# Absolute maxima of the context moved from the first to the second stage of a cross attention, and block loads asked for ahead of stores

### Which function is being tuned?

```python
q = (query @ Wq + bq).reshape(B, Nq, H, D).transpose(0, 2, 1, 3)
k = (key_value @ Wk + bk).reshape(B, Nkv, H, D).transpose(0, 2, 1, 3)
v = (key_value @ Wv + bv).reshape(B, Nkv, H, D).transpose(0, 2, 1, 3)
attn = jnp.einsum('bhqd,bhkd->bhqk', q, k) * scale
attn = jnp.clip(attn, -CLAMP, CLAMP)
attn = jax.nn.softmax(attn, axis=-1)
attn = jnp.where(jnp.any(jnp.isnan(attn)), jnp.asarray(1.0 / Nkv, attn.dtype), attn)
x = jnp.einsum('bhqk,bhkd->bqhd', attn, v).reshape(B, Nq, Cq)
```

### What was edited?

The absolute maxima are no longer taken in the first stage. SyncE loads each half block a second time in the second stage, into one of two buffers (`dabs`), behind the keys and values of the same turn, and waits for the maximum of two turns back. VectorE takes one maximum after the fourth clamp of each group of seven. The probabilities have four buffers instead of seven, which makes room for `dabs`. In the first stage of both 16-wide cross attentions the load of block b+2 is asked for before the store of block b.

```diff
-        absmax = area(24576, 2, BLOCKS)
+        absmax = area(24576, 2 * BLOCKS)
...
-        PR = 7
+        PR = 4
         P16 = area(3072, PR, 1024)
+        dabs = area(7168, 2, BK)
+        abs_in = [sem(f"absmax_block_loaded{i}") for i in range(2)]
...
+        TURN = KEYS_RING * PER_BLOCK
...
                 if not first:
                     sp.wait_ge(split_ready["lo"], b + (b0 - 1))
-                    if i == 0:
-                        sp.wait_ge(abs_done, b * 2 - 2)
...
             with sp.Fori(0, BLOCKS // 2 - 1) as k:
                 for u in range(2):
+                    load(k * 2 + (2 + u), u, False)
                     store(k * 2 + u, u)
-                    load(k * 2 + (2 + u), u, False)
...
                 sp.dma_start(VS[:, r, :], Vd[b, half, :, :]).then_inc(kv_in[r], 16)
+                if i == 0:
+                    if s >= 2:
+                        sp.wait_ge(abs_done, s - 1)
+                    sp.dma_start(dabs[:, s % 2, :], d["ctxT1" if half == 0 else "ctxR"][:, b * BK:b * BK + BK]
+                                 ).then_inc(abs_in[s % 2], 16)
...
-            def take_abs(b, u):
-                dve.wait_ge(block_in[u], (b - u) * 16 + 32)
-                for k, src in enumerate((d1, d2)):
-                    nc.vector.tensor_reduce(absmax[:, k, bass.ds(b, 1)], src[:, u, :], AX, ALU.max,
-                                            apply_absolute_value=True).then_inc(abs_done, 1)
...
-                    if ahead is not None and i == 0 and j == 12:
-                        take_abs(ahead, u)
-            if i == 0:
-                take_abs(0, 0)
-                take_abs(1, 1)
...
-                    tile_slots(dve, TILES, 4 * PR, (clamp, 0))
+
+                    def take_abs(s, u):
+                        dve.wait_ge(abs_in[u], (s - u) * 8 + 16)
+                        nc.vector.tensor_reduce(absmax[:, bass.ds(s, 1)], dabs[:, u, :], AX, ALU.max,
+                                                apply_absolute_value=True).then_inc(abs_done, 1)
+
+                    def turn(n, tiles):
+                        for k in range(tiles):
+                            clamp(n * TURN + k, k)
+                            if k % PER_BLOCK == 3:
+                                s = k // PER_BLOCK
+                                take_abs(n * KEYS_RING + (s + half * BLOCKS), s % 2)
+                    with dve.Fori(0, TILES // TURN) as n:
+                        turn(n, TURN)
+                    turn(TILES // TURN, TILES % TURN)
+                dve.wait_ge(abs_done, 2 * BLOCKS)
+                S.link(nc.vector.tensor_reduce(cabs[:, 0:1], absmax, AX, ALU.max))
```

More of the change, by code:

```diff
@@ L412, in probs @@
                                          ).then_inc(p16_done, 1)
-                tile_slots(act, TILES, 4 * PR, (probs, 0))
+                tile_slots(act, TILES, TURN, (probs, 0))
         def x16_pe(S, l):
@@ L484, in scores @@
                 def scores(t, k):
-                    s, n = half * BLOCKS + k // PR, slice(k % PR * 128, k % PR * 128 + 128)
+                    s, n = half * BLOCKS + k // PER_BLOCK, slice(k % PER_BLOCK * 128, k % PER_BLOCK * 128 + 128)
                     u = (s + 1) % KEYS_RING
-                    if k % PR == 0:
+                    if k % PER_BLOCK == 0:
                         pe.wait_ge(kv_in[s % KEYS_RING], (t - k) * 4 + (112 * (s // KEYS_RING + 1) + 16 + 800 * i))
@@ L500, in gather @@
                         c = 32 * (j % 4)
-                        a = k % PR * 136 + j * 17
+                        a = k % PER_BLOCK * 136 + j * 17
                         last = nc.tensor.matmul(ps[c:c + 17, 4 + half, j // 4 * 128:j // 4 * 128 + 128],
-                                                VS[:, (half * BLOCKS + k // PR) % KEYS_RING, a:a + 17], P16[:, k % PR, j * 128:j * 128 + 128],
+                                                VS[:, (half * BLOCKS + k // PER_BLOCK) % KEYS_RING, a:a + 17], P16[:, k % PR, j * 128:j * 128 + 128],
                                                 start=False, stop=False, skip_group_check=True)
@@ L507, in x16_pe @@
                                  skip_group_check=True)
-                tile_slots(pe, TILES, 4 * PR, (scores, 2), (gather, 0))
+                tile_slots(pe, TILES, TURN, (scores, 2), (gather, 0))
             S.eng.wait_ge(*S.at("dve", "UT"))
@@ L566, in k_low, with block @@
                                         ALU.subtract).then_inc(kl_done, 1)
-            def take_abs(b, u):
-                dve.wait_ge(block_in[u], (b - u) * 16 + 32)
-                for k, src in enumerate((d1, d2)):
-                    nc.vector.tensor_reduce(absmax[:, k, bass.ds(b, 1)], src[:, u, :], AX, ALU.max,
-                                            apply_absolute_value=True).then_inc(abs_done, 1)
-            def block(b, u, more, ahead=None):
+            def block(b, u, more):
                 for j in range(16):
@@ L587, in x16_dve @@
                 for u in range(2):
-                    block(k * 2 + u, u, True, k * 2 + (2 + u))
+                    block(k * 2 + u, u, True)
             block(BLOCKS - 2, 0, True)
@@ L593, in x16_dve @@
             if i == 0:
-                dve.wait_ge(abs_done, 2 * BLOCKS)
-                S.link(nc.vector.tensor_reduce(cabs[:, 0:1], absmax.rearrange("p k b -> p (k b)"), AX, ALU.max))
                 S.link(nc.vector.tensor_scalar(runmax[:, :], runmax[:, :], LOW - 1.0e4, 1.0e4 - HIGH, ALU.max, ALU.min))
```

### What did one profiled run look like?

The page is one execution under the profiler, slowest core; times in us unless marked ns, Lnnn a source line. Parts: engine busy times, 40 slices in busy tenths (PEclk is TensorE's granted clock), DMA queues, the critical chain, the costliest instruction groups (busy, mean ns, idle before and its releaser), DMA issues.

```text
span 3421.1 us, 57369 instructions
## 1 busy us (share of the span) xinstructions
PE 2656.2 (78%) x21228; PEld 1612.0 (47%) x21228; DVE 1852.0 (54%) x2369; ACT 1476.0 (43%) x1954; POOL 482.9 (14%) x346
## 2 busy tenths in 40 slices
PE   5777998557768950288799999999983888899546
PEld 3332555541226630133377776777763344455324
DVE  7999664447763446599832322222225899200453
ACT  2222985018876600011166666666630333698000
POOL 1110000000000005200033333333310221000000
PEclk8998998565589965599999999999985999899778
DMA  3445774244200024311122222222202444775232
GB/s 139 132 132 156 143 148 101 92 165 121 81 4 0 0 85 126 102 37 44 40 73 69 73 70 69 70 72 70 73 22 98 132 150 135 162 149 109 77 86 88
DMA packets 199502, 316.13 MB, mean 92 GB/s; under 512 B 49412, under 2 KB 146904, under 8 KB 198120
## 3 DMA queue, kind: packets, MB, share of 16 engines
q1 hardware_dynamic: 194280, 297.91, 31.6%
q0 software_dynamic: 5120, 16.78, 1.7%
HBM read 261.51 MB, written 53.12 MB: 92 GB/s over the span
## 4 chain that ended last, share of the span: by engine, by line
PE 56%; DVE 25%; issue 9%; ACT 4%; DMA 2%; POOL 2%; DVEq 1%; SPq 0%; ACTq 0%; POOLq 0%
PE ps L205 25%; PE ps L830 11%; DVE big L556 7%; PE ps L502 6%; PE ps L493 6%; DVE newmax L907 4%; PE ps L456 2%; DVE big L565 1%; PE ps L1443 1%; POOL big L1834 1%; PE ps L194 1%; ACT big L1317 1%; PE ps L1115 1%; DMA big<-in_ctxT 1%; PE ps L2080 1%
## 5 line engine op out<-in xcount | busy, mean ns | idle before, releaser
L205 PE MATMUL ps<-big 128*128 128x512 f16 (+8 forms) x3708 | 753.5, 351 | 61.6 <-POOL big L650 42.0
L929 DVE TENSOR_TENSOR big<-big 128x1024 f16<-128x1024 f32 x196 | 240.2, 1226 | 587.6 <-ACT big L749 587.6
L205 PEld LDWEIGHTS ps<-big 128*128 128x128 f16 (+3 forms) x3708 | 381.1, 111 | 339.1 <-issue 53.0
L556 DVE TENSOR_REDUCE big<-ps 128x896 f32 (+1 forms) x448 | 462.0, 1083 | 14.0 <-PE ps L456 11.7
L830 PE MATMUL ps<-big 128*128 128x193 f16 x4704 | 424.4, 246 | 0.0
L830 PEld LDWEIGHTS ps<-big 128*128 128x128 f16 x4704 | 398.1, 97 | 46.8 <-DVE big L929 0.5
L411 ACT ACTIVATE big<-ps 128x1024 f32<-128x1024 f32 x392 | 400.4, 1024 | 37.9 <-PE ps L493 8.9
L953 POOL TENSOR_TENSOR big<-big 128x578 f16<-128x578 f32 x196 | 289.4, 1478 | 806.8 <-ACT big L755 806.8
L456 PE MATMUL ps<-big 128*128 128x448 f16 x896 | 255.9, 370 | 101.9 <-DVE big L556 96.3
L748 ACT ACTIVATE big<-ps 128x1024 f16<-128x1024 f32 x196 | 200.6, 1023 | 305.8 <-PE ps L205 305.8
L205 PE MATMUL ps<-big,weights_even 128*128 (+5 forms) x620 | 223.1, 465 | 114.3 <-ACT big L1289 48.8
(11 more groups left out here) (389 smaller groups left out, 2744.7 us busy)
## 6 DMA issues: line engine op xcount, KB each, us to landing
big<-in_ctx_tiles SPq DMA_DIRECT2D x196, 289.0 KB, 2.8
big<-keys_split SPq DMA_DIRECT2D x336, 112.0 KB
values<-big SPq DMA_DIRECT2D x28, 952.0 KB, 6.8
big<-values SPq DMA_DIRECT2D x56, 476.0 KB
keys_split<-big SPq DMA_DIRECT2D x56, 448.0 KB, 3.4
big<-in_ctxT SPq DMA_DIRECT2D x84, 224.0 KB
big<-in_l0f_w SPq DMA_DIRECT2D x16, 1024.0 KB, 7.7
big<-in_ctxT SPq DMA_DIRECT2D x28, 448.0 KB, 7.1
```

The lines of the kernel that those rows point to most:

```text
L205: last = nc.tensor.matmul(out, a, b, start=(i == 0), stop=(i == len(pairs) - 1))
L556: nc.vector.tensor_reduce(maxes[:, bass.ds(b * 2 + j // 8, 1), 2 * (j % 8):2 * (j % 8) + 2].rearrange("p o h -> p (o h)"), ps[:, j % 2 * 2 ...
L929: nc.vector.tensor_tensor(Pl[:, u, :], P[:, u, :], Ph[:, u, :], ALU.subtract).then_inc(lo_done, 1)
```

### How fast was the old version?

| | before |
|---|---|
| time, median of 3 | 3432.78 us (3426.76 to 3443.47) |
| profiled execution | 3422.89 us, span 3421.1 us |
| TensorE busy | 2656.2 us (78%) |
| VectorE busy | 1852.0 us (54%) |
| ScalarE busy | 1476.0 us (43%) |
| GpSimd busy | 482.9 us (14%) |
| granted TensorE clock, mean | 0.873 of full speed |

### What was expected?

The prediction took VectorE to pace the first stage and TensorE to be nearly full in the second (48.56 of 50 us). It summed -23 + 9 = -14 us to 3418 us, range 3404 to 3432.

### What happened to the run time?

The edit hardly moved the run time (-0.37%).

| | before | after |
|---|---|---|
| median | 3426.62 us (20 runs, 3420.5 to 3443.47) | 3417.78 us (20 runs, 3403.48 to 3427.55) |
| ratio | 1 | 0.9963, 95% interval 0.995 to 0.9977 |
| profiled span | 3421.1 us | 3416.4 us |
| TensorE clock, mean | 0.873 | 0.871 |

The ratio stands for 12.7 us less (0.37%), the interval for 8 to 17 us. One correction to the text ahead: the largest absolute value of the context does not go into the decision on the `isnan` branch. It is the scale by which the second layer's cross attention rounds the context. No number depended on that.

The account below looks back on a forecast made before the run.

Parts of the forecast that it names:

- First stage: First 16-wide cross attention, first stage: 24 loop reductions costing 24.8 us leave VectorE's path, less 2 us for gaps: -23 us.
- new gaps: First stage's loop: 2 us allowed for new small gaps, as nothing else was expected to step in early.
- The four reductions of the first two blocks: First stage, blocks 0 and 1: these reductions (4.1 us) were probably free already, while the first block still climbs through other engines.
- Order of loads and stores: First stage: loads asked for earlier feed ScalarE, which is far from full, and bring nothing to speak of.
- Second stage: Reductions of 1.03 us between clamps delay the next by 0.6 to 0.7 us; about 0.3 us mostly lost 28 times: +9 us.
- the slack of the gather: Second stage: TensorE's gather started about 0.35 us after the clamp it needs had ended.
- The transfers: Second stage: added block loads, 12.8 MB in all, raise the DMA share from 0.72 to some 0.9, with no wait expected.
- The way to a slower kernel that was named: Second stage: late keys and values, 1.3 us per block, +36 us, 3455 us; chance 0.07 for slower by over 0.5%.
- Four probability buffers: Second stage: four instead of seven do not bind, since scores run only two tiles ahead.

### Why was the prediction right, and where its terms were off?

**The main cause.** VectorE paces the first stage of the first cross attention; 24 reductions of 1.08 us were taken out of its loop there and the stage fell from 289.5 to 265.2 us. With 24 such reductions put back and nothing else, it took 287.2 us. The same reductions in the second stage cost 5.1 us there, because TensorE paces it and VectorE has room.

**First stage, forecast -23 us, measured -24.3 us.** The forecast was 24.8 us of work in the loop less 2 us for new gaps. The loop itself, from the first maximum of a set to the maximum over all blocks, fell from 280.9 to 257.9 us, by 23.0 us. The difference to 24.8 us was not in gaps, though: VectorE's idle time in the loop rose by only 0.3 us (3.8 to 4.1 us), while its busy time fell by 23.3 us (277.1 to 253.8). Neighbouring instructions of VectorE overlap in the profile: a pair of the reductions began at 106.82 us and the next instruction at 108.80, so a pair is worth 1.98 us and the twelve pairs 23.8 us, most of the way to the measured fall. The other 1.3 us of the 24.3 lie ahead of the loop, where none of the 24 reductions were: from the first key remainder to the first set maximum it took 8.6 us before and 7.3 us after, with a granted TensorE clock of 0.81 and 0.96 in this stretch. With the 24 reductions put back it took 7.1 us, so this part does not come from them. The four reductions of the first two blocks were called free already, and they were: VectorE waited 5.81 us for its first key remainder before and 9.98 us after, 4.17 us more, just what the four had taken (4.1 us).

**Order of loads and stores, forecast nothing, measured nothing.** With the old order put back the changed kernel's first stage took 265.1 us (265.2); with the new order alone the kernel before took 289.4 us (289.5).

**Second stage, forecast +9 us, measured +5.1 us from the reductions: the mis-sized term.** The step was that each reduction between two clamps makes the next clamp late, that TensorE's gather cannot hide the last 0.3 us of it, and that this is lost 28 times. The mechanism holds: with the reductions cut to 8 columns the stage was 5.1 us shorter, and with the full reductions in quarters behind four clamps 4.9 us shorter. The size was too large: 5.1 / 28 = 0.18 us each. The estimate had the clamp 0.6 to 0.7 us late and the slack of the gather at 0.35 us. In the trace after, the clamp behind a reduction starts 1.60 us after the clamp ahead of it (335.13 and 336.73) instead of 1.10, so it is 0.5 us late, as it starts while the reduction is still ending. Less 0.35 us of slack this leaves 0.15 us, and the gathers are 1.30 us apart instead of 1.10, a delay of 0.20 us.

**The transfers, forecast a DMA share of 0.9 and no wait, measured 0.82 to 0.90 and no wait.** A reduction that begins at 343.66 us has its load asked for at 328.63 us, 15 us ahead. With only two of the 28 added loads the second stage took 227.2 us, as with all of them (227.1 us). The way to a slower kernel that was named, keys and values arriving late, did not open.

**Four probability buffers, forecast not to bind.** They did not: with the reductions cut to 8 columns and four buffers, TensorE is busy 50.00 of 50 us in the second stage, as before.

**What the forecast did not have: the clock, +2.7 us.** TensorE is busy for about a third of the time while VectorE prepares the maxima for the second stage. Windows of the kernel before: stretch, length, busy time of PE, PEld, DVE, ACT and POOL, then the granted clock, the DMA share and GB/s. Behind them is a row of the timeline, four matmuls of the scores:

```profile
331.00:341.00 10.00, 3.50 (x8) 1.49 (x8) 6.21 (x8) 1.77 (x3) 0.00 (x0) 0.50 1.04 215
341.00:345.00 4.00, 2.55 (x15) 1.39 (x14) 0.37 (x1) 2.09 (x3) 0.00 (x0) 0.90 0.99 192
345.00:350.00 5.00, 4.81 (x90) 2.85 (x92) 3.25 (x6) 4.53 (x6) 0.00 (x0) 1.00 0.12 35
```
```profile
344.58 0.61 PE L493 MATMUL ps<-big 98*128 98x256 f16 x4 [0.68 <-ACT big L411]
```

The same stretch of the kernel after, and again four matmuls of the scores:

```profile
308.00:318.00 10.00, 3.61 (x8) 1.50 (x8) 6.13 (x7) 1.77 (x3) 0.00 (x0) 0.50 1.03 207
318.00:323.00 5.00, 3.97 (x12) 1.84 (x12) 0.20 (x1) 1.84 (x3) 0.00 (x0) 0.50 0.48 110
323.00:327.50 4.50, 4.50 (x52) 2.23 (x54) 2.48 (x4) 2.79 (x4) 0.00 (x0) 0.57 0.00 0
```
```profile
322.83 1.04 PE L499 MATMUL ps<-big 98*128 98x256 f16 x4 [0.26 <-ACT big L417]
```

The preparation and the load on TensorE are alike (3.50 and 3.61 of 10 us at 0.50, the lower level of 1.2 GHz). Before, the clock was at 2.4 GHz for the first scores. After, it still was at 1.2 GHz, and four matmuls of the scores took 1.04 us twice, at 322.83 and 324.78 us, instead of 0.61. What this costs is seen from the run with the 24 reductions put back, whose stage ended at about its old time and whose clock was 1.00 from 340 to 350 us: up to the first exponential it took 12.2 us against 13.5 in the changed kernel, and the second stage 225.7 us against 227.1, so 1.3 and 1.4 us. (Against the kernel before the first of them shows as 1.1 us and the second as 1.7 us, 222.0 us with next to no reductions against 220.3. The maximum over all collected absolute maxima, some 0.2 us, has moved from the one stretch to the other.) All five kernels whose first exponential came at 321 to 323 us have 13.5 or 13.6 us up to it, all three where it came at 342 to 344 us 12.2 to 12.4 us.

The Trainium skill, "TensorE: Matmul & The Clock Gate", section "What's actually happening", says that the gate's observation runs freely and does not start anew with a kernel, so that the moment of the rise varies, by 500 ns to either side, with where the first matmul falls. The trace agrees that it varies, but by more: the first matmul behind TensorE's pause came at 337.50 us before, and from 341.93 us on, 4.4 us later, matmuls ran at the higher clock; after, it came at 314.39 us, and they did so only from about 326.7 us on, some 12.3 us later. The matmuls ahead of the scores were the same. That the moment alone decides is argued and not shown, as no run moved the stage and nothing else.

**The sum.** -24.3 us in the first stage, +1.1 us up to the first exponential and +6.8 us in the second stage make -16.4 us, and the later start of the layer's work, +1.4 us, makes -15.0 us at the end of the second stage. The forecast was -14 us; the ratio of the whole time gives -12.7 us (8 to 17 us). Behind the first stage 7.9 us were lost, 5.1 to the reductions and 2.7 to the clock, where 9 us were forecast, all for the reductions: the near hit owes something to a term that was too large by 3.9 us and a missing one of 2.7 us, which went against each other.

That the time forecast, 3418 us, meets the measured median of 3417.78 us is luck. It was reckoned from the first three runs of the kernel before (median 3432.78 us), and over 20 runs that kernel has 3426.62 us. From there -14 us gives 3412.6 us, 5 us below the measured median. The two medians themselves are only 8.8 us apart.

**Why the pair of profiles shows only 4.7 us.** Behind the first layer's cross attention no change of the kernel moved a mark steadily, but the rest of the network took 2838.6 us before and 2849.0 us after (span less the time at which the layer's result is added, 582.5 and 567.4 us). This does not follow the change: the kernel before with the new order alone has 2849.2 us there, and the changed kernel with two added loads 2838.9 us. Of the 10 us, 3.3 lie between 651.8 and 727.4 us of the kernel before (75.6 us against 78.9, with a granted clock of 0.82 against 0.78), 3.3 between there and 1232.6 us (505.3 against 508.5 us, 0.75 against 0.74), and 3.4 behind the fourth layer's cross attention. The last are seen at the very end, before and after:

```profile
3400.69 5.20 PE L205 MATMUL ps<-big,weights_odd 128*128 128x128 f32 x32 [0.58 <-DVE big L2178]
...
3408.00 3.72 PE L205 MATMUL ps<-weights_odd,big 128*128 128x256 f32 x16 [2.12 <-DVE big L2181]
```
```profile
3392.68 6.79 PE L205 MATMUL ps<-big,weights_odd 128*128 128x128 f32 x32 [0.59 <-DVE big L2187]
...
3401.58 5.41 PE L205 MATMUL ps<-weights_odd,big 128*128 128x256 f32 x16 [2.11 <-DVE big L2190]
```

The same matmuls, 1.6 and 1.7 us longer; the granted clock was 0.85 from 3395 to 3417 us before and 0.74 from 3387 to 3412 us after. Over the 20 runs of the changed kernel the time goes with the mean granted clock, from 3403.48 us at 0.875 to 3427.55 us at 0.867. What sets in which runs the clock is lower is open.

### What carries over to other kernels?

Here work that an engine did in the stage it paces was worth nearly its full busy time (23.0 of 24.8 us) when it was moved to a stage that another engine paces, even at the price of loading the data again: 12 MB of further loads cost nothing at a DMA share of 0.9. In the new stage ask for the longest piece that fits between two operations of the steady rhythm, not for the free share: VectorE had over a third of its time free, and a piece of 1.08 us still cost 0.18 us, while pieces of 0.38 us in gaps of 0.41 us cost nothing that the stage shows (222.2 us against 222.0 with next to no reductions). A wait that a profile shows on an engine off the bottleneck (14.5 us of ScalarE for its loads) can be removed entirely without moving the time: the first stage took 289.5 us with it and 289.4 us without. And a forecast of a time is only as good as the time it starts from: three runs of the kernel before had a median 6 us above that of 20.

### What did the runs show of the hardware that was not expected?

The start of the second stage lost 2.7 us to TensorE's clock when it came some 22 us earlier, with the same matmuls ahead of its scores, and lost nothing when 24 reductions put it back to its old time. A pair of VectorE's reductions, 1.08 us each, holds it for 1.98 us, as neighbours overlap; taking out the 24 whose row has 24.8 us freed 23.3 us of its busy time. Outside the stretch that was changed, the rest of one network took between 2838.6 and 2849.2 us in kernels that have the same instructions there, and 2862.5 us in the changed kernel with the old order of loads, so a gain of 15 us is better read from marks inside the layer and not from one pair of spans.
